# Step 12's product with C of each batch is computed by GpSimd instead of VectorE

## The edit

GpSimd makes the products of steps 4 and 12 of each batch; VectorE's scan of step 12 writes to `state`, as that of step 4 does, and waits for GpSimd's product of before. The counts in the waits follow. The tile `b_parts`, used only ahead of the loop and at its start, now lies in the memory of `yrow`, and the first write to `yrow` waits until the parts are stored.

```diff
-GP_STEP = 4
+GP_STEPS = (4, 12)
...
-        b_parts = sb("b_parts", [P, 3, 2, T], BF16)
...
+        b_parts = yrow[:, :, :, :].rearrange("p a c d -> p (a c d)")[:, 0:3 * T].bitcast(BF16).rearrange(
+            "p (a g t) -> p a g t", a=3, g=2)
...
         def gp_prods(s):
 
-            return (s + N - 1 - GP_STEP) // N
+            return sum((s + N - 1 - n) // N for n in GP_STEPS)
...
-                            if n == GP_STEP:
+                            if n in GP_STEPS:
                                 pool.wait_ge(scan_done, s + 1)
                                 pool.wait_ge(c_in[u % 2], (u // 2 + 1) * 16)
                                 wait(pool, sum_done, sums(s - 2))
                                 nc.gpsimd.tensor_tensor(prod[:, i], state[:], c_all[:, u % 2, i][:, None, :].broadcast_to([P, HC, T]),
                                                         ALU.mult).then_inc(gp_prod_done, 1)
-                                pool.wait_ge(gp_prod_done, b + 1)
+                                pool.wait_ge(gp_prod_done, gp_prods(s + 1))
...
                 act.wait_ge(y_tr, y * 2 + half + 1)
+                if y == 0 and half == 0:
+                    for g in range(2):
+                        act.wait_ge(parts_out[g], NG // 2 * 48)
...
-                if (s - 2) % N == GP_STEP:
+                if (s - 2) % N in GP_STEPS:
                     wait(dve, scan_done, s - 1)
...
-                        if n == GP_STEP:
-                            wait(dve, gp_prod_done, b)
+                        if n in GP_STEPS:
+                            wait(dve, gp_prod_done, gp_prods(s))
                             into = state[:].rearrange("p c t -> p (c t)")
...
-                        if n == GP_STEP:
+                        if n in GP_STEPS:
                             continue
```

## The program it belongs to

```python
xn = layernorm(x)
delta, Bmat, Cmat = split(xn @ W_deltaBC.T)            # 64, 16, 16 columns
delta = softplus(delta @ W_dt.T + b_dt)                # (32, 512, 256)
deltaA = exp(delta[..., None] * A)                     # 16 states per feature
BX = delta[..., None] * Bmat[:, :, None, :] * xn[..., None]
hs[t] = deltaA[t] * hs[t - 1] + BX[t]                  # a scan over the 512 positions
y = einsum('blds,bls->bld', hs, Cmat) + D * xn         # the products with C, summed over 16 states
# each of 8 experts takes 128 positions of every batch: gather, W1, gelu, W2, times gate, scatter-add
out = x + y + experts(xn)
```

## Where the time went without the edit

| | before |
|---|---|
| median of three runs | 2448.2 us |
| profiled execution's own time | 2447.02 us |
| its span | 2445.2 us |
| granted TensorE clock, mean | 0.986 |
| VectorE busy | 2384.4 us (98%) |
| TensorE busy | 2307.3 us (94%) |
| GpSimd busy | 2127.3 us (87%) |
| ScalarE busy | 1945.9 us (80%) |

### Profiler output for the unedited kernel

The page is one execution under the profiler, slowest core; times in us unless marked ns, Lnnn a source line. Parts: engine busy times, 40 slices in busy tenths (PEclk is TensorE's granted clock), DMA queues, the critical chain, the costliest instruction groups (busy, mean ns, idle before and its releaser), DMA issues. The chain is left out here.

```text
span 2445.2 us, 33085 instructions
## 1 busy us (share of the span) xinstructions
PE 2307.3 (94%) x10748; PEld 1812.6 (74%) x10748; DVE 2384.4 (98%) x2042; ACT 1945.9 (80%) x3374; POOL 2127.3 (87%) x1204
## 2 busy tenths in 40 slices
PE   7749999999999999999999999999999999999995
PEld 4427777777777777777777777777777777777774
DVE  6899999999999999999999999999999999999996
ACT  7747878788888888888888888878888888788873
POOL 4427999999999899999999999999999989999996
PEclk9969999999999999999999999999999999999997
DMA  9956464534445444444545354454545354454433
GB/s 343 336 202 222 131 186 130 152 95 134 118 120 139 117 129 112 135 118 100 156 102 152 96 144 103 113 137 120 141 107 139 99 143 110 112 145 105 97 103 52
DMA packets 120924, 335.87 MB, mean 137 GB/s; under 512 B 17488, under 2 KB 69808, under 8 KB 104112
## 3 DMA queue, kind: packets, MB, share of 16 engines
q1 hardware_dynamic: 65776, 249.60, 29.4%
q0 software_dynamic: 53760, 83.92, 19.5%
q10 hardware_dynamic: 1216, 0.23, 0.0%
HBM read 256.61 MB, written 91.75 MB: 142 GB/s over the span
## 5 line engine op out<-in xcount | busy, mean ns | idle before, releaser
L566 POOL TENSOR_TENSOR ysum<-ysum,prod 128x1024 f32<-128x1024 f32 x448 | 1198.7, 2676 | 55.1 <-DVE prod L971 46.0
L960 DVE TENSOR_TENSOR_SCAN bank_x<-decay,bank_x 128x1024 f32<-128x1024 f32 x480 | 1097.3, 2286 | 4.3
L1113 PE MATMUL bank_l<-ext,w_sb 128*128 128x256 f32 x4096 | 970.7, 382 | 52.4 <-ACT og L725 38.9
L1177 PE MATMUL bank_l<-w_sb,hid 128*128 128x256 f32 x4096 | 952.6, 383 | 0.0
L1113 PEld LDWEIGHTS bank_l<-ext,w_sb 128*128 128x128 f32 x4096 | 758.3, 191 | 203.6 <-ACT og L725 47.1
L1177 PEld LDWEIGHTS bank_l<-w_sb,hid 128*128 128x128 f32 x4096 | 762.7, 190 | 159.0 <-issue 52.5
L700 ACT ACTIVATE hid<-bank_l,b_all 128x256 f32<-128x256 f32 x1024 | 431.0, 474 | 372.7 <-PE bank_l L1113 372.3
L691 ACT ACTIVATE decay<-delta,a_sb 128x511 f32<-128x511 f32 x1024 | 640.2, 707 | 1.2
L902 DVE TENSOR_TENSOR bank_x<-du,bank_b 128x1024 f32<-128x1024 f32 x512 | 616.2, 1203 | 0.0
L971 DVE TENSOR_TENSOR prod<-bank_x,c_all 128x1024 f32<-128x1024 f32 x480 | 583.8, 1216 | 0.1
L522 POOL DMA_INDIRECT out<-og,idx_all x256 | 410.3, 1603 | 43.8 <-POOL ysum L566 38.2
(11 more groups left out here) (101 smaller groups left out, 1653.3 us busy)
## 6 DMA issues: line engine op xcount, KB each, us to landing
c_all<-bc_rows SPq DMA_DIRECT2D x128, 1024.0 KB, 5.1
w_sb<-in_w SPq DMA_DIRECT2D x32, 1024.0 KB, 10.6
decay<-in_x SPq DMA_DIRECT2D x32, 512.0 KB, 6.8
xn_rows<-c_all SPq DMA_DIRECT2D x32, 512.0 KB, 6.5
out<-yrow POOLq DMA_DIRECT2D x32, 512.0 KB, 6.3
xr<-xn_rows SPq DMA_DIRECT2D x30, 512.0 KB, 6.2
bc_rows<-prod SPq DMA_DIRECT2D x32, 192.0 KB, 5.1
rank<-bc_rows SPq DMA_DIRECT2D x32, 128.0 KB, 5.9
```

Of the source, the lines that this page charges most:

```text
L566: nc.gpsimd.tensor_tensor(ysum[:, m % 2], first, prod[:, i], ALU.add).then_inc(sum_done, 1)
L960: nc.vector.tensor_tensor_scan(into, decay[:, k % 2, i].rearrange("p c t -> p (c t)"), bank_x[:, s % 2], 0.0, ALU.mult, ALU.add).then_inc( ...
L1113: i = nc.tensor.matmul(bank_l[(q + v) % 2][:, (f % 2) * UT:(f % 2 + 1) * UT], w1_sb[:, e2, hc, f * P:(f + 1) * P], ext[:, v % 2, hc], star ...
L1177: i = nc.tensor.matmul(o, hid[:, w % 2, f, c * K:(c + 1) * K], w2_sb[:, w_par, f], start=False, stop=(f == FC - 1 and c == UB - 1))
```

## Measured

| | before | after |
|---|---|---|
| median (4 runs each) | 2447.99 us | 2476.58 us |
| profiled execution's span | 2445.2 us | 2474.7 us |
| granted TensorE clock, mean | 0.986 | 0.978 |
| VectorE busy | 2384.4 us | 2359.0 us |
| GpSimd busy | 2127.3 us | 2199.9 us |

A forecast was written before the change was run, and what follows sets the result against it. GpSimd was to become the bound at 71.3 us a batch against VectorE's 69.2 us: 1.2 us more over 32 batches is 38 us, less some 6 us at start and end, so 2448 + 32 = 2480 us, range 2460 to 2498.

The forecast's parts named there:

- GpSimd's room: Main loop: GpSimd's waits for VectorE, at step 12's add, come to 1.3 us a batch; its other gaps are not such waits.
- The price of the product: GpSimd at step 12: the added product costs 2.4 us, plus 0.1 us until the add that follows it.
- The batch: Main loop: GpSimd's batch becomes 70.1 - 1.3 + 2.5 = 71.3 us, longer than VectorE's 69.2 us.
- The start and the end: Outside the steady loop GpSimd has more room, which takes some 6 us off the 38 us lost over 32 batches.
- Where VectorE stands: Main loop: as GpSimd's lag grows, VectorE ends up waiting at the free product buffers or the next batch's du.
- the step on VectorE's side: Main loop: one product fewer saves VectorE 0.91 us a batch, from 70.1 us to 69.2 us.
- the way to the other side: GpSimd's remaining gaps shrink, its batch fits under 69.2 us, 29 us are saved: 2419 us; faster by over 0.2% had chance 0.10.

## Afterwards

### Why the prediction was right

The forecast was 2480 us (2460 to 2498), 32 us slower; measured were 2476.58 us, 28.6 us slower. The main cause is that GpSimd, which had about 1.1 us of slack in a batch, got 2.2 us more work (2.4 us from end to end), and so took VectorE's place as the bound of the loop: a batch takes 71.23 us, where it took 70.13 us. In that batch GpSimd waits for no other engine. Its work without the product is 71.23 - 2.23 = 69.0 us, which is where the slack of 1.1 us comes from.

- GpSimd's room. The forecast read it from the one place where GpSimd waited for VectorE, an add of step 12, as 1.3 us a batch, and took the other gaps for fixed. The reading of the gaps held, and the room was 0.2 us too large: over the run the waits of GpSimd's adds for VectorE's products fell from 48.0 to 7.5 us, while the gaps of 0.79, 0.30 and 0.17 us at gathers and scatters stayed. GpSimd was busy for 72.6 us more, and 40.5 us of it went into the old waits; 72.6 - 40.5 = 32 us is close to the 29.5 us by which the profiled span grew.
- The price of the product. 2.4 us and 0.1 us until the add were charged; it took 2.33 and 0.07 us. By the distances between its neighbours' starts, which take account of overlap, it added 2.23 us: from step 11's add to delta it is 7.58 us with the product, and 5.35 us in a kernel that has it at step 14. Its recorded length, 2.90 us here and 3.28 us behind a DMA issue, would have been too much, since its record begins (1232.76 us) while the add ahead of it still runs (until 1233.33 us).
- The batch. 71.3 us were forecast and 71.23 us came. That it came so close has some luck in it: the room was taken 0.2 us too large and the price 0.1 to 0.3 us too large, and these nearly cancel. That the length of GpSimd's chain decides was shown by changing it in several places. With this product whole and another GpSimd add, six steps earlier, cut to a sixty-fourth, the kernel took 2437.43 us. With delta and du moved ahead of the product, the same work in another order, it took 2477.16 us, within 1 us. With a square that adds 1.64 us to GpSimd's chain in the kernel before, and VectorE's work as it was, it took 2462.76 us, half of the loss. With the second product at step 14 instead of 12, behind a scatter, where it adds 2.43 us and not 2.23, a batch took 0.23 us more and the kernel 2485.89 us.
- The start and the end. 32 batches of 1.2 us were charged, and 6 us were taken off. From the first store of y to the third from last the profiled run grew by 33.6 us in 29 batches, 1.16 us each; from there to the last store it took 3.3 us less than before, and the first store came no later than before (342.43 us against 342.96 us, in a loop that began 0.8 us earlier), though two batches and the moved parts of B lie ahead of it. 32 batches of 1.16 us are 37 us and the span grew by 29.5, so the term was 7.6 us. Its sign had a reason; its size of 6 us was worked out from nothing, and came close by luck.
- Where VectorE stands. "At the free product buffers or at the next batch's du" was half right: 24.2 us for du and, not forecast, 15.0 us for ScalarE's decays, which themselves waited 19.7 us for GpSimd's delta, and 12.1 us for TensorE's spread row of B, where the runs do not show why it came late. Its list of waits has none for the free buffers.
- What failed is the step on VectorE's side, the batch "which would then be 69.2 us", and with it the 2419 us of the way to the other side. The sum did not need it, as GpSimd's number was larger. With the relief alone, step 12's product on GpSimd cut to 8 of each 512 elements, the kernel took 2439.01 us: a batch of 69.94 us, since VectorE then waited 0.55 us for the decay of step 15, which ScalarE makes behind gelus that waited for TensorE. This wait was left out of the forecast. So the 0.91 us that a VectorE product is worth on its own engine was worth 0.2 us here: the next bound, the chain from TensorE through ScalarE's decays, lay right below the old one. Which of the two engines limits that chain is not shown.

The Trainium skill, GPSIMD Engine Reference, section "3.1 Elementwise — side-by-side cycle accounting", has about 2.6 cycles per element for a GpSimd operation with two inputs. At the 1.2 GHz that it uses, an estimate for 1024 elements is 2.2 us; the trace has 2.33 us for the product and 2.36 us for an add, and, below the estimate, 1.84 us for the square of one tile. The Trainium skill, SBUF — State Buffer, section "Who interferes with whom", says that a VectorE instruction with at most one input in SBUF, outside its two-port modes, does not contend with GpSimd. VectorE's scans and products here read one input in PSUM and one in SBUF, and the trace agrees: with 73 us more of GpSimd's work, the scan of 2286 ns kept its length and the product went from 1216 to 1215 ns.

### What to carry to other kernels

Before moving work from the busiest engine to one that is less busy, read the receiver's slack from its waits for the giver, not from its busy share: here 92% busy meant about 1.1 us of room in 70, because its other gaps belong to its own DMA issues. Price the moved work by the distance between its neighbours, since records overlap. And take for the giver's gain the next bound, not its own saving: with next to no cost on the receiver (the moved product cut to 0.24 us), this move gave 9 us and not 29.

### What the runs showed of the hardware that was not expected

A GpSimd multiply of a tile by itself, in place, took 1.84 us for 128 x 1024 float32 from the end of the instruction ahead, and a multiply of two tiles of that size 2.33 us; they added 1.64 and 2.24 us to GpSimd's chain. The first also had no wait for its own end behind it, and the runs do not separate the two differences. The same product put behind a scatter's issue lengthened GpSimd's chain by 2.43 us, and put behind an add by 2.23 us.
